# Lists of tokens for the experts, made chunk by chunk in the first stage; the bias row added by GpSimd

## The chip, the cores and the metric

One core of one Trainium2 chip. The metric is the device time of one execution in microseconds (us). The engines are TensorE (PE in the profile; PEld is its loading of weights), VectorE (DVE), ScalarE (ACT), GpSimd (POOL) and SyncE (SP), which here only issues transfers.

## What is computed

An attention and a mixture of eight experts, both on the same normalised x, and both added to x. B = 2, S = 2048, D = 512, 16 heads of 32, each expert 256 wide, two experts for each token.

```python
def reference(x, ...):
    xn = layernorm(x)
    q, k, v = heads(xn @ Wq + bq), heads(xn @ Wk + bk), heads(xn @ Wv + bv)
    scores = q @ k.T / sqrt(32) + slope[head] * distance[key]
    attn = softmax(where(causal, scores, lowest))
    a = (attn @ v) @ Wo + bo
    router_in = norm_w * xn * rsqrt(mean(xn * xn) + 1e-6)
    probs = softmax(router_in @ router_w.T)
    topw, topi = top_k(probs, 2); topw = topw / sum(topw)
    y = sum over the two experts e of topw * (silu(xn @ gate_w[e]) * (xn @ up_w[e])) @ down_w[e]
    return x + a + 4 * y
```

## The kernel before

Everything is fp32, and a product is mostly made of three products of halves: an fp32 number is split in a high half (ScalarE rounds it to fp32r) and a low half (VectorE or GpSimd subtracts the high one). The program is four stages, one behind the other, in which each engine has its own list of instructions in a fixed order and waits on semaphores.

**First stage**, `project()`, 0 to 333 us: eight chunks of 512 tokens (T = 4096). For each chunk TensorE runs eight tiles of q and k (`qk_tile`, g = 0 to 7, twelve matmuls each) and four of v (`v_tile`, j = 0 to 3), into a ring of four banks of `pj`; from g = 4 on it transposes the next chunk's x (`transpose_x`) ahead of each tile. ScalarE makes the high halves of q and k (`qk_hi`, L670) in four buffers, VectorE the low ones (`qk_low`, L765); SP stores both, and a buffer is free again when its store has landed. VectorE also makes the low halves of x (L760), and takes v with its bias (`keep_values`, L774); GpSimd makes the low halves of v (`v_low`, L621). The router is `router_rows` (eight matmuls into `pr`, L949, behind the eighth q/k tile), `take_rows` (VectorE, L780), `turn_logits` (four transposes, L956, behind the second v tile) and `route` (VectorE, at the chunk's end): the logits, their maxima and the indices, kept in `top_val` and `top_idx`. In the seventh and eighth chunk VectorE also takes maxima of the first head's scores (`take_maximum`), which TensorE makes among its tiles, three tiles ahead at most; `fold_maxima` and `maxima_rows` end them, and the first attention product waits for these rows. The last chunk has its router four tiles earlier. SP loads small inputs at the start, and clears `list_d`, a list in DRAM of (token, share) pairs for 71 tiles of 128 slots.

**Attention**, `attend()`, 333 to 1492 us: 32 heads in a fixed order of units: S (scores), M (maxima for the next head) and V (product with v). A unit's product with v is whole fp32 (`W`, L1532: two matmuls, no low half) or a pair of halves (`P`, L1535 and L1536, the low half made by GpSimd, L1173). The last head takes its units by `LAST_WHOLE`: 28 whole, six pairs. There VectorE also runs `place_tokens`, some 45 small operations among the units, with `count_tokens` (two fp32 matmuls) on TensorE ahead of S9: they find, from `top_idx`, the slot of each token in the list of its experts.

**Output**, `output()`, 1492 to 1606 us: 16 units of 256 tokens. SP loads sums and x, VectorE multiplies by the inverses (`context`, L1750), makes the low halves of the experts' weights (`weights_low`, L1759) and of the sums (`context_low`, L1755), and in `take(u)` adds the bias row to the rows of x (L1764) and then the product (L1769). TensorE multiplies by Wo (L1826). SP waits for `take(u)`, stores it, and goes on to the next loads. GpSimd scatters the 64 columns of pairs into `list_d` (L1708), loads the whole list (L1712), takes out the rows of the first five tiles (L1716), and fetches two of them (L1723).

**Experts**, `experts()`, 1606 to 1972 us: 71 tiles of 128 slots. It is not changed.

## Time and profile before

| | us |
|---|---|
| time, median of three runs (1971.75 to 1975.67) | 1973.87 |
| profiled execution | 1973.7 |
| its span | 1971.8 |
| TensorE busy | 1900.6 (96%) |
| VectorE busy | 1505.7 (76%) |
| ScalarE busy | 1395.7 (71%) |
| GpSimd busy | 1348.1 (68%) |

The profile is of one execution. A row of a timeline gives the start in us from the span's start, the duration, and in square brackets how long the engine had been idle and what released it; like instructions in a row are merged (x4), and matmuls overlap their neighbours, so that the distance of two starts says more than a duration. A row of waits gives who waited for whom, the total in us, how often, and the longest.

### The profile page before, as it was taken

The numbers are of one execution on the slowest core, as the hardware profiler recorded it, in microseconds if no ns is written. First come the engines' busy times: TensorE is split into PE (matmuls) and PEld (weight loads), VectorE is DVE, ScalarE is ACT, GpSimd is POOL, SyncE is SP. The second block draws the span as 40 slices with busy tenths as digits, with TensorE's granted clock in tenths as the row PEclk, the third lists the DMA queues.
The fourth block names the chain that finished last, engine by engine and source line by source line (L and its number), as shares of the span: only waits on it lengthen the run. The fifth ranks groups of instructions, "written<-read, shape, count | busy, mean of one in ns | idle before, by whom it ended". The sixth has DMA issues, their size and how long they took to land. (4 is left out here: it accounts for less than half of the span.)

```text
span 1971.8 us, 38992 instructions
## 1 busy us (share of the span) xinstructions
PE 1900.6 (96%) x8656; PEld 1427.3 (72%) x8657; DVE 1505.7 (76%) x3466; ACT 1395.7 (71%) x2728; POOL 1348.1 (68%) x1183
## 2 busy tenths in 40 slices
PE   7999999999999999999999999999998989999997
PEld 5787777677767777777677777777756667888885
DVE  5454566888988989889899898898966866666664
ACT  4333323898999989999999899998973225555554
POOL 4111113788988989889889898898947716666664
PEclk9999999999999999999999999999998999999999
DMA  8577758242242332423324224233225775555553
GB/s 268 192 263 258 275 174 284 74 106 71 68 110 61 93 84 62 114 62 78 99 62 103 72 66 111 62 94 83 62 72 171 232 240 96 105 105 106 108 102 65
DMA packets 119241, 242.13 MB, mean 123 GB/s; under 512 B 17632, under 2 KB 54368, under 8 KB 112896
## 3 DMA queue, kind: packets, MB, share of 16 engines
q1 hardware_dynamic: 101120, 205.84, 35.6%
q0 software_dynamic: 18080, 35.81, 9.4%
q8 instruction: 18, 0.29, 0.1%
q14 instruction: 23, 0.19, 0.0%
HBM read 139.28 MB, written 104.21 MB: 123 GB/s over the span
## 5 line engine op out<-in xcount | busy, mean ns | idle before, releaser
L1173 POOL TENSOR_TENSOR probs_lo<-probs,probs_hi 128x512 fp32r<-128x512 f32 x781 | 984.1, 1290 | 163.5 <-ACT probs L1208 161.6
L1207 ACT ACTIVATE probs_hi<-s_ps 128x512 fp32r<-128x512 f32 x905 | 602.1, 665 | 88.2 <-DVE s_ps L1280 83.2
L1208 ACT ACTIVATE probs<-s_ps 128x512 f32<-128x512 f32 x964 | 613.4, 670 | 10.4 <-DVE s_ps L1280 6.5
L1259 DVE TENSOR_REDUCE m_part<-m_ps 128x1 f32<-128x512 f32 x744 | 490.5, 684 | 9.7 <-PE m_ps L1500 5.8
L1516 PE MATMUL s_ps<-q_st,k_st 100*128 100x512 f32 (+3 forms) x880 | 328.6, 414 | 16.8 <-ACT probs L1208 11.7
L1500 PE MATMUL m_ps<-k_st,q_st 98*128 98x512 f32 (+2 forms) x840 | 281.6, 376 | 0.5 <-DVE m_part L1256 0.5
L1535 PE MATMUL o_ps<-probs_hi,v_split 128*96 128x512 f32 (+3 forms) x720 | 268.2, 382 | 1.7 <-POOL probs_lo L1173 1.7
L1256 DVE CUSTOM_DVE_ANT_0 m_ps<-m_ps,mask_row 128x128 f32<-128x128 f32 x496 | 241.7, 497 | 24.8 <-PE m_ps L1500 18.4
L1536 PE MATMUL o_ps<-probs_lo,v_split 128*96 128x512 f32 (+3 forms) x720 | 260.3, 364 | 0.0
L1516 PEld LDWEIGHTS s_ps<-q_st,k_st 100*128 100x128 f32 x880 | 162.0, 190 | 103.2 <-ACT probs L1208 38.3
L621 POOL TENSOR_TENSOR v_rows<-v_raw,v_rows 128x512 fp32r<-128x512 f32 x32 | 41.3, 1292 | 227.6 <-ACT v_rows L677 227.6
L1500 PEld LDWEIGHTS m_ps<-k_st,q_st 98*128 98x128 f32 x840 | 156.6, 190 | 50.9 <-issue 10.2
L1943 POOL DMA_INDIRECT out<-y,tile_rows x71 | 117.0, 1648 | 79.3 <-DMA out<-y,tile_rows 64.4
L1516 PE MATMUL s_ps<-q_last,k_last 100*128 100x512 f32 (+3 forms) x400 | 144.7, 402 | 5.1 <-ACT probs L1208 4.8
L1536 PEld LDWEIGHTS o_ps<-probs_lo,v_split 128*96 128x96 f32 x720 | 118.3, 164 | 37.7 <-issue 5.9
L1535 PEld LDWEIGHTS o_ps<-probs_hi,v_split 128*96 128x96 f32 x720 | 117.9, 164 | 29.5 <-issue 9.0
L1532 PE MATMUL o_ps<-probs,v_split 128*96 128x512 f32 (+3 forms) x320 | 138.1, 527 | 0.0
L1500 PE MATMUL m_ps<-k_last,q_last 98*128 98x512 f32 (+3 forms) x400 | 134.1, 376 | 0.0
L1280 DVE TENSOR_TENSOR s_ps<-s_ps,consts 128x256 f32<-128x256 f32 (+1 forms) x320 | 116.4, 381 | 14.1 <-PE s_ps L1516 11.5
L1535 PE MATMUL o_ps<-probs_hi,v_last 128*96 128x512 f32 (+3 forms) x340 | 125.7, 379 | 0.0
L1267 DVE TENSOR_TENSOR probs_lo<-s_ps,probs_hi 128x512 fp32r<-128x512 f32 x124 | 85.4, 689 | 50.3 <-ACT s_ps L1208 45.1
L1536 PE MATMUL o_ps<-probs_lo,v_last 128*96 128x512 f32 (+3 forms) x340 | 122.8, 364 | 0.0
(236 smaller groups left out, 3636.8 us busy)
## 6 DMA issues: line engine op xcount, KB each, us to landing
...
```

What stands on the lines that cost most here:

```text
L1173: nc.gpsimd.tensor_tensor(*low_operands(u), ALU.subtract).then_inc(lo_ready_pool, 1)
L1207: nc.scalar.activation(probs_hi[:, P_SLOT[u]], scores, ACT.Exp, scale=SCALE)
L1208: nc.scalar.activation(scores if kind == "Q" else probs[:, P_SLOT[u]], scores, ACT.Exp, scale=SCALE).then_inc(p_ready, 1)
L1256: V.tensor_tensor_reduce(scores, scores, mask_row[:, M_WIDE - w:], 1.0, NEG, ALU.add, ALU.max, top).then_inc(m_taken, 1)
L1259: V.tensor_reduce(top, scores, AX.X, ALU.max).then_inc(m_taken, 1)
L1280: V.tensor_tensor(blocks, blocks, t["consts"][:, 2:3, :].to_broadcast([P, len(at), P]), ALU.add).then_inc(s_masked, 1)
L1500: nc.tensor.matmul(m_ps[:, m % M_BUFS, 0:w], q_st[r][0:ROW_MAX, qt * P:(qt + 1) * P], k_st[r][0:ROW_MAX, k0:k0 + w], start=True, stop=True ...
L1516: last = nc.tensor.matmul(s_ps[:, S_BANK[u], at:at + w], k_st[r][0:ROWS, kt * P:(kt + 1) * P], q_st[r][0:ROWS, q0:q0 + w], start=True, sto ...
L1532: last = nc.tensor.matmul(dst, values.bitcast(F32), probs[here], start=(kt == 0), stop=True, skip_group_check=True)
L1535: nc.tensor.matmul(dst, values, probs_hi[here], start=(kt == 0), stop=True, skip_group_check=True)
L1536: last = nc.tensor.matmul(dst, values, probs_lo[here], start=False, stop=True, skip_group_check=True)
L1943: nc.gpsimd.indirect_dma_start(out=out, out_offset=bass.IndirectOffsetOnAxis(ap=rows[:, r:r + 1], axis=0), in_=y[:, p, :], in_offset=None, ...
```

## The change

The placing of tokens goes from the last head into the first stage. In each chunk the router's matmuls come ahead of the fifth q/k tile, its transposes ahead of the seventh, and `route` and the new `choose` (which expert is hot for which token) stand behind `qk_low(6)`. `count` (two fp32 matmuls of 40 columns) ahead of the second v tile counts the tokens ahead of each; `positions` turns the counts into slots; `list_tokens` (GpSimd) scatters the chunk's eight columns of pairs and waits for their landing. In the last chunk all that comes four tiles earlier, and `tiles_of_experts` makes the tables of tiles. Each expert has a region of its own in `list_d` (384 rows of 128 pairs), cleared by six transfers instead of one. At the start of attention GpSimd fetches the 71 used rows by one indirect transfer (`fetch_lists`), and in the last head TensorE turns them and `make_lists` makes the shares. The last head takes every second unit as a pair (17 whole, 17 pairs). In the output stage GpSimd has no scatters, and adds the bias row (`add_bias`); VectorE's `take` loses that addition.

The diff, cut to its core ("..." for what is left out):

```diff
 
...
+        def no_tokens():
+            for row in range(0, LIST_ROWS, NMT):
+                n = min(NMT, LIST_ROWS - row)
+                yield t["list_d"][row * P:(row + n) * P, :].rearrange("(p n) o -> p (n o)", p=P), t["no_pairs"][:, 0:2 * n]
 
...
-                             (t["list_d"].rearrange("(p n) o -> p (n o)", p=P), t["no_pairs"]),
+                             (pairs[:, :, :, :].rearrange("p a k c -> p (a k c)"), t["token_pairs"]),
+                             *no_tokens(),
...
+            def list_tokens(c, par):
+                pool.wait_ge(pos_ready, c + 1)
+                pool.sem_inc(held, 1)
+                for j in range(TPC):
+                    for n in range(TOP_K):
+                        at = TOP_K * j + n
+                        nc.gpsimd.indirect_dma_start(
+                            out=t["list_d"], out_offset=bass.IndirectOffsetOnAxis(ap=pos[par][:, at:at + 1], axis=0),
+                            in_=chunk_pairs[par][:, j, n, :], in_offset=None).then_inc(listed, 16)
+                pool.wait_ge(listed, 16 * TPC * TOP_K * (c + 1))
+                pool.sem_inc(pairs_used, 1)
...
                 for par in range(2):
                     for j in range(TPC):
                         v_low(2 * i + par, par, j)
+                    list_tokens(2 * i + par, par)
             for j in range(TPC):
                 v_low(NCH - 2, 0, j)
+            list_tokens(NCH - 2, 0)
 
             pool.wait_ge(pj_ready, NJ * (NCH - 1) + 1)
             for p in range(2):
                 pool.wait_ge(xn_stored[p], 16 * NCH // 2)
             for r in range(1, HEADS_RING):
                 ones(r)
+            list_tokens(NCH - 1, 1)
             for j in range(TPC):
                 v_low(NCH - 1, 1, j)
 
...
                 step(last)
-                nc.vector.tensor_copy(top_val[:, bass.ds(TPC * c, TPC), :], best[:, :, :])
-                step(nc.vector.tensor_copy(top_idx[:, bass.ds(TPC * c, TPC), :], best_at[:, :, :]))
...
+            def choose(c, par):
+                step(nc.vector.tensor_copy(idx_f[:, :, :], best_at[:, :, 0:TOP_K]))
+                step(nc.vector.tensor_tensor(hot[:, :, :, :].rearrange("p j k e -> p (j k) e"),
+                                             idx_f[:, :, :].rearrange("p j k -> p (j k)").unsqueeze(2).to_broadcast([P, TPC * TOP_K, E]),
+                                             numbers.unsqueeze(1).to_broadcast([P, TPC * TOP_K, E]), ALU.is_equal))
+                step(nc.vector.tensor_tensor(both[:, 0:TPC], hot[:, :, 0], hot[:, :, 1], ALU.add))
+                for j in range(TPC):
+                    last = nc.vector.tensor_tensor(ahead_of[:, j + 1], ahead_of[:, j], both[:, j], ALU.add)
+                    if j < TPC - 1:
+                        step(last)
+                last.then_inc(hot_ready, 1)
+                dve.wait_ge(pairs_used, c + 1)
+                nc.vector.tensor_copy(chunk_pairs[par][:, :, :, 0], pairs[:, bass.ds(TPC * c, TPC), :, 0])
+                for n in range(TOP_K):
+                    nc.vector.tensor_tensor(chunk_pairs[par][:, :, n, 1].bitcast(F32), best[:, :, 1 - n], best[:, :, n], ALU.subtract)
+            def positions(c, par, last=False):
+                dve.wait_ge(hot_ready, c + 1)
+                dve.wait_ge(counted, c + 1)
+                if last:
+                    nc.vector.tensor_scalar(padded_i[:, :], pr[:, HOT:HOT + E], float(P - 1), None, ALU.add)
+                step(nc.vector.tensor_tensor(base[:, :, :], pr[:, 0:HOT].rearrange("p (j e) -> p j e", j=TPC),
+                                             regions[:, :].unsqueeze(1).to_broadcast([P, TPC, E]), ALU.add))
+                nc.vector.tensor_copy(ahead_of[:, 0], ahead_of[:, TPC]).then_inc(ranked, 1)
+                for n in range(TOP_K):
+                    ins = nc.vector.tensor_tensor(hot[:, :, n], hot[:, :, n], base[:, :, :], ALU.mult)
+                step(ins)
+                step(nc.vector.tensor_reduce(pos_f[:, :], hot[:, :, :, :].rearrange("p j k e -> p (j k) e"), AX.X, ALU.add))
+                nc.vector.tensor_copy(pos[par][:, :], pos_f[:, :]).then_inc(pos_ready, 1)
...
+            def tiles_of_experts():
+                shift = P.bit_length() - 1
+                step(nc.vector.tensor_scalar(padded_i[:, :], padded_i[:, :], shift, shift, ALU.logical_shift_right,
+                                             ALU.logical_shift_left))
+                step(nc.vector.tensor_copy(padded[:, :], padded_i[:, :]))
+                step(nc.vector.tensor_tensor_scan(ends_e[:, :], t["ones"][:, 0:E], padded[:, :], 0.0, ALU.mult, ALU.add))
...
+                step(nc.vector.tensor_tensor(row_f[:, :], row_f[:, :], first_p[:, :], ALU.add))
+                step(nc.vector.tensor_copy(row_at[:, :], row_f[:, :]))
+                nc.vector.tensor_scalar(row_at[:, :], row_at[:, :], shift, None, ALU.logical_shift_right).then_inc(rows_placed, 1)
+                yield
...
             dve.sem_inc(x_loaded[0], 16)
             norm_stats(0, 0, first=True)
             normalise(0, 0)
...
                         mean_square(c + 1)
                     if ahead and g == G:
                         router_scale(c + 1, 1 - par)
-                    if last and g == G:
+                    if g == routed:
                         take_rows(c)
-                    if last and g == G + 3:
+                    if g == routed + 2:
                         route(c, par)
-                if not last:
-                    take_rows(c)
+                        choose(c, par)
+                    if last and g == G + 1:
+                        positions(c, par, last=True)
+                    if last and g > G + 1:
+                        next(pieces)
                 for j in range(TPC):
+                    if last:
+                        next(pieces)
                     beside(2 * G + j)
                     if last and j == 1:
                         fold_maxima()
                     if last and j == TPC - 1:
                         maxima_rows()
                     keep_values(c, j)
-                if not last:
-                    route(c, par)
+                    if not last and j == 1:
+                        positions(c, par)
+                if last:
+                    for _ in pieces:
+                        pass
...
                 pe.wait_ge(rw_ready, 1)
-                pe.wait_ge(r_used, c + 1)
+                pe.wait_ge(ranked, c + 1)
...
+            def count(c):
+                pe.wait_ge(r_used, c + 2)
+                pe.wait_ge(hot_ready, c + 1)
+                flat = "p j e -> p (j e)"
+                nc.tensor.matmul(pr[:, 0:HOT + E], t["ones"], ahead_of[:, :, :].rearrange(flat), start=True, stop=False)
+                nc.tensor.matmul(pr[:, 0:HOT + E], t["triu"], both[:, :, :].rearrange(flat), start=False, stop=True).then_inc(counted, 1)
...
+                routed = 0 if last else G
                 for g in range(2 * G):
                     if ahead and g >= G:
                         transpose_x(c + 1, 1 - par, g - G)
-                    if last and g == G:
+                    if g == routed:
                         router_rows(c, par)
-                    if last and g == G + 2:
+                    if g == routed + 2:
                         turn_logits(c)
+                    if last and g == G + 1:
+                        count(c)
                     qk_tile(c, par, g, first_maxima[g])
-                if not last:
-                    router_rows(c, par)
                 for j in range(TPC):
+                    if not last and j == 1:
+                        count(c)
                     if last and j == 2:
                         pe.wait_ge(m_taken, M_SLOTS)
                         nc.tensor.transpose(mp[0:QT, 0:P], m_max[:, :], ident).then_inc(m_scored, 1)
                     v_tile(c, par, j, first_maxima[2 * G + j])
-                    if not last and j == 1:
-                        turn_logits(c)
 
             with nc.tensor.Fori(0, NCH // 2 - 1) as i:
                 chunk(2 * i, 0, True)
                 chunk(2 * i + 1, 1, True)
             chunk(NCH - 2, 0, True, first_maxima=FIRST_MAXIMA[0])
...
+            def fetch_lists():
+                pool.wait_ge(rows_placed, 1)
+                nc.gpsimd.indirect_dma_start(out=tile_pairs[:, :, :].rearrange("p n c -> p (n c)"), out_offset=None,
+                                             in_=t["list_d"].rearrange("(r n) c -> r (n c)", n=P),
+                                             in_offset=bass.IndirectOffsetOnAxis(ap=t["row_at"][:, 0:1], axis=0)
+                                             ).then_inc(pairs_loaded, 16)
+                pool.wait_ge(pairs_loaded, 16)
+                nc.gpsimd.tensor_copy(tile_ids[:, :], tile_pairs[:, :, 0]).then_inc(ids_ready, 1)
+            fetch_lists()
             step_n(0, before=False)
             with nc.gpsimd.Fori(0, LOOPS) as i:
                 for k in range(1, HEADS_RING + 1):
...
+                act.wait_ge(leads_ready, 1)
+                nc.scalar.activation(of_size[:, :], size[:, :], ACT.Exp, scale=-1.0)
+                nc.scalar.activation(of_lead[:, :], lead[:, :], ACT.Exp, scale=-1.0).then_inc(leads_raised, 1)
 
...
-            def place_tokens():
...
+            def make_lists():
+                dve.wait_ge(pairs_turned, 1)
...
                         maxima_rows(n + 1)
                     if pieces and kind == "S":
-                        for _ in range((u >= 3) + (u >= 8) + (u >= 13)):
...
-            def count_tokens():
+            def turn_lists():
...
-                nc.tensor.matmul(m_ps[:, 0, 0:TT * E], t["triu"], hot2, start=True, stop=True)
-                nc.tensor.matmul(m_ps[:, 0, TT * E:2 * TT * E], t["ones"], hot2, start=True, stop=True).then_inc(counted, 1)
+                pe.wait_ge(ids_ready, 1)
+                nc.tensor.transpose(m_ps[:, 0, 0:P], tile_ids[:, :], ident)
+                nc.tensor.transpose(m_ps[:, 0, P:2 * P], tile_pairs[:, :, 1].bitcast(F32), ident).then_inc(pairs_turned, 1)
...
                     pe.wait_ge(st_loaded[r1], 16 * ST_DMAS * st_round)
                 for kind, u, back in ATTEND if maxima else LAST_ATTEND:
-                    if not maxima and (kind, u) == ("S", 9):
-                        count_tokens()
...
-            pool.wait_ge(tokens_placed, 1)
-            for a in range(TT):
-                for k in range(TOP_K):
-                    nc.gpsimd.indirect_dma_start(
...
-                        in_=pairs[:, a, k, :], in_offset=None).then_inc(listed, 16)
-            pool.wait_ge(listed, 16 * TT * TOP_K)
-            nc.gpsimd.dma_start(t["lists"][:, :, :].rearrange("p n c -> p (n c)"),
...
+            def take_tile_rows():
+                pool.wait_ge(lists_ready, 1)
+                for n in range(5):
+                    nc.gpsimd.tensor_copy(tile_rows[:, n:n + 1], t["lists"][:, n:n + 1, 0]).then_inc(rows_ready, 1)
+            def fetch(n):
                 pool.wait_ge(rows_ready, n + 1)
                 nc.gpsimd.indirect_dma_start(out=xg[n][:, :], out_offset=None, in_=t["xn_d"],
                                              in_offset=bass.IndirectOffsetOnAxis(ap=tile_rows[:, n:n + 1], axis=0)
                                              ).then_inc(xg_loaded[n], 16)
+            def add_bias(u):
+                r = u % X_RING
+                pool.wait_ge(x_loaded[r], 16 * (u // X_RING + 1))
+                nc.gpsimd.tensor_tensor(xb[:, r], xb[:, r], bo_row[:, :].unsqueeze(1).to_broadcast([P, TPU, D]),
+                                        ALU.add).then_inc(xb_ready, 1)
+            pool.wait_ge(bo_loaded, 16)
+            for u in range(NU):
+                add_bias(u)
+                if u == X_RING - 1:
+                    take_tile_rows()
+                if u == X_RING:
+                    pool.wait_ge(inv_stored, 64)
+                    fetch(0)
+            pool.wait_ge(inv_spread, NU // 2)
+            fetch(1)
 
...
-            act.wait_ge(tokens_placed, 1)
+            act.wait_ge(o_added, 2 + QCS * (NH - 1))
...
             def take(u):
                 r = u % X_RING
-                dve.wait_ge(x_loaded[r], 16 * (u // X_RING + 1))
-                V.tensor_tensor(xb[:, r], xb[:, r], bo_row[:, :].unsqueeze(1).to_broadcast([P, TPU, D]),
-                                ALU.add).then_inc(xb_ready, 1)
                 dve.wait_ge(projected, 2 + u + 1)
```

## Rows read from the trace of the kernel before

**Rows 1.** Busy time by stage: stretch, us, engines, PEclk, DMA share, GB/s.

```profile
0.00:333.00 333.00, 313.20 (x1416) 254.18 (x1418) 188.19 (x557) 109.94 (x212) 70.74 (x51) 1.00 0.72 244
...
1492.00:1606.00 114.00, 104.65 (x416) 77.97 (x414) 95.24 (x96) 31.40 (x32) 69.90 (x70) 0.97 0.74 234
1606.00:1972.00 366.00, 347.89 (x1704) 281.18 (x1704) 219.60 (x358) 199.34 (x355) 214.14 (x277) 0.98 0.53 106
```

**Rows 2.** Timeline of PE, fifth chunk: start us, us, engine, line, operation, tiles.

```profile
190.83 0.60 PE L899 MATMUL xt<-consts,xs 128*128 128x128 f32 x4
...
197.57 0.40 PE L949 MATMUL pr<-x_hi,rw 128*128 128x512 f32 x1
...
199.43 1.10 PE L929 MATMUL pj<-w_hi,x_hi 128*128 128x512 f32 x4
...
204.94 0.60 PE L956 MATMUL pr<-consts,logit_rows 128*128 128x128 f32 x4
205.30 1.18 PE L929 MATMUL pj<-w_hi,x_hi 128*128 128x512 f32 x4
```

**Rows 3.** Timeline of DVE in the fifth chunk.

```profile
191.78 0.75 DVE L765 SCALAR_TENSOR_TENSOR qk_lo<-pj,b_col,qk_hi 128x512 fp32r<-128x512 f32 x1 [4.23 <-ACT qk_hi L670]
192.45 0.17 DVE L723 RECIPROCAL rms<-rsd 128x4 f32<-128x4 f32 x1
...
193.54 0.69 DVE L760 TENSOR_TENSOR x_lo<-xt,x_hi 128x512 fp32r<-128x512 f32 x1
...
199.41 0.75 DVE L765 SCALAR_TENSOR_TENSOR qk_lo<-pj,b_col,qk_hi 128x512 fp32r<-128x512 f32 x1 [0.32 <-ACT qk_hi L670]
...
211.80 0.21 DVE L785 COPY halves<-pr 128x64 f32<-128x64 f32 x1
...
213.71 0.26 DVE L798 COPY top_val<-best 128x32 f32 x1
```

**Rows 4.** Timeline of PE in the last head.

```profile
1456.81 1.02 PE L1532 MATMUL o_ps<-probs,v_split 128*96 128x512 f32 x2
...
1458.76 1.02 PE L1532 MATMUL o_ps<-probs,v_split 128*96 128x512 f32 x2
...
1459.85 1.02 PE L1532 MATMUL o_ps<-probs,v_split 128*96 128x512 f32 x2
...
1476.60 0.40 PE L1535 MATMUL o_ps<-probs_hi,v_split 128*96 128x512 f32 x1
...
1477.30 1.02 PE L1532 MATMUL o_ps<-probs,v_split 128*96 128x512 f32 x2
...
1481.09 0.74 PE L1535 MATMUL o_ps<-probs_hi,v_split 128*96 128x512 f32 x1 [1.68 <-POOL probs_lo L1173]
```

**Rows 5.** Waits, first stage: who waited for whom, us, times, longest.

```profile
ACT qk_hi L670 <- DMA q_lo_d<-qk_lo: 59.1, 22, 5.6
```

**Rows 6.** Groups of POOL from the last head to the output stage's end.

```profile
L1708 POOL DMA_INDIRECT list_d<-pairs,slot x64 | 68.7, 1074 | 19.4 <-issue 19.4
```

**Rows 7.** Timeline of SP's queue at the start.

```profile
10.26 0.67 SPq L518 DMA_DIRECT2D list_d<-in_no_pairs  x1
```

**Rows 8.** Timeline of DVE at the start.

```profile
21.12 1.61 DVE L752 TENSOR_SCALAR ms<-ssq 128x4 f32<-128x4 f32 x1 [4.17 <-ACT squares L655]
```

**Rows 9.** Timeline of POOL at the start and at the first attention head.

```profile
18.13 4.57 POOL L590 TENSOR_TENSOR w_lo<-v_raw,w_hi 128x2048 fp32r<-128x2048 f32 x1
...
337.45 1.27 POOL L1173 TENSOR_TENSOR probs_lo<-probs,probs_hi 128x512 fp32r<-128x512 f32 x1 [1.20 <-ACT probs L1208]
```

**Rows 10.** Timeline of PE at the first attention head.

```profile
334.83 0.47 PE L1516 MATMUL s_ps<-q_st,k_st 100*128 100x512 f32 x1 [1.34 <-DMA q_st<-m_rows]
```

**Rows 11.** Waits of the output stage.

```profile
POOL lists L1712 <- DMA list_d<-pairs,slot: 4.2, 1, 4.2
```

**Rows 12.** Groups of DVE, output stage: count, busy us, mean ns, idle before, releaser.

```profile
L1764 DVE TENSOR_TENSOR xb<-xb,bo_row 128x1024 f32<-128x1024 f32 x16 | 20.0, 1247 | 0.3 <-DMA bo_row<-in_bo 0.3
...
L1750 DVE TENSOR_TENSOR sums<-sums,inv_ps 128x1024 f32<-128x1024 f32 x15 | 18.2, 1217 | 16.4 <-DMA sums<-ctx_d 16.4
```

290 lines of the change are left out of this document (109 added, 181 removed).

## The prediction, made before the changed kernel was run

> **What bounds the kernel now.** I read the busy times by stage first [rows 1]. In the first stage TensorE works 313.2 of 333.0 us, in the output stage 104.65 of 114.0, in the experts' stage 347.89 of 366.0: it bounds all three, and the reader is to see that VectorE has 95.24 of 114 us in the output stage, so that there it is a near second. The experts' stage is not touched. A gain can come from TensorE's idle 9.35 us in the output stage and from TensorE's own work in the last head; a loss comes wherever the new steps of the first stage, which hang on VectorE, put TensorE to waiting. So next I read, in one chunk, when TensorE reaches its steps [rows 2] and when VectorE reaches its own [rows 3], then the start, the end of the first stage, the last head and the output stage.
>
> The profiled execution took 1973.7 us (span 1971.8 and 1.9 around it), 0.2 below the median of 1973.87, so sums go on 1973.7. About 0.2%, 4 us, is what a measurement of this kernel can tell from no change.
>
> **The router, second to sixth chunk.** Work of TensorE moves and hardly grows: the eight router matmuls (1.86 us, 197.57 to 199.43) go from behind the eighth q/k tile to ahead of the fifth, the four transposes of the logits (0.36 us, 204.94 to 205.30) from behind the second v tile to ahead of the seventh q/k tile [rows 2]. New are two fp32 matmuls of 40 columns. The count of the last head, two of 256 columns, cost 0.86: the value product after it starts 1.95 us after the one before (1456.81 to 1458.76), the next 1.09 later [rows 4]. 40 of 256 columns are 0.13; I take 0.3 with its start.
>
> What matters is who comes late. In the chunk shown, VectorE reaches the fifth low half only at 191.78, having sat idle for 4.23 us [rows 3]: ScalarE, which makes the high half, waits for earlier halves to be stored (59.1 us in 22 waits over the stage [rows 5]). So that time is set by transfers and doesn't move with TensorE. Behind it stand the router's scale (192.45 to about 193.5: five operations in 1.09 with their gaps) and now the copy of the logits, 0.69 like the same shape at 193.54 [rows 3]: ready at 194.2. TensorE comes to the transposes of x ahead of the seventh tile at 190.83 + 1.86 = 192.7, leaves them at 193.05, and waits 1.1 us for that copy. The count then waits for the choice. VectorE has the seventh low half at 199.41 + 0.67 = 200.1; routing took 1.91 (211.80 to 213.71 [rows 3]); seven small operations at 0.22 (the five above) are 1.5: 203.5. TensorE's second v tile began at 205.30 - 0.36 - 2.75 = 202.2 (two tiles between 199.43 and 204.94 [rows 2]); with the moved transposes and the wait of 1.1, less the 0.25 that it formerly waited later, it comes to 203.4. The count ends at 203.9, the third v tile begins at 206.6 instead of 205.30: **+1.3**. The same working in the five chunks (second to sixth) gives 1.2, 1.1, 1.3, 1.3 and 2.7, together **+7.6**; -0.4 each if VectorE were in time (the formerly waited time back, less the count), 2.7 each if all were like the worst: -2 to +13.
>
> Hidden, I think: VectorE's positions (seven small operations, 1.5) after the second v tile, since four banks of products lie between it and TensorE; and GpSimd's eight scatters a chunk, 8 x (1.07 + 0.30) [rows 6] and a landing, behind the low halves of v: 11 to 15 us of a chunk's 38, on an engine that works 70.74 of 333 us [rows 1]. If the landing took a whole chunk, the copies of pairs two chunks on would wait; nothing near that is seen. In the eighth chunk the scatters stand ahead of the low halves of v; what that costs is in the bound of the first attention head below.
>
> **Start.** SP issues six more transfers ahead of the inputs of the router (0.6 to 0.7 us each [rows 7]), 3.9 us. Most is hidden: VectorE is held until 22.73 at a 128x4 operation that took 1.61 us instead of 0.17 [rows 3, 8], and GpSimd's 128x2048 subtraction ended at 18.13 + 4.57 = 22.70 [rows 9]. I take **+1.3** for what is left and the five constants, between 0 and 3.
>
> **Seventh and eighth chunk.** There VectorE also takes maxima of the first head, 0.69 each, and TensorE may score only two or three tiles ahead of it. Routing and choice, now in one piece, are 1.9 + 1.5 + 0.6 (copies of pairs) = 4.0; two scored tiles cover 1.4. The eighth chunk so loses 2.7, plus the count 0.3, the later fold of the maxima 0.35, and a piece of the tile table (three or four small operations, 0.65) ahead of the rows of maxima that the first attention product waits for (334.83, [1.34 <-DMA q_st<-m_rows], [rows 10]): **+4.0** (1 to 6). The seventh has fewer maxima: **+1.6** (0 to 4).
>
> **First attention head.** GpSimd now first fetches the lists: waits, issues an indirect transfer, waits for its landing, copies. An indirect issue is 1.07 + 0.30 [rows 6]; the landing is not seen here: between 1.9 and the 4.2 us that the last scatter kept GpSimd waiting [rows 11]. Behind it queue the low halves of the probabilities, the first at 337.45 after 1.20 us of idle [rows 9]. I take **+2.8**, 0 to 4.
>
> **Last head.** Eleven units go from one fp32 value product to a pair of halves. With its score product a whole one takes 1.09 (1458.76 to 1459.85), a pair 0.70 (1476.60 to 1477.30) [rows 4]: 11 x 0.39 = 4.3 less work, and the count's 0.86 for two transposes of 0.22. GpSimd has to make eleven low halves more, at 1.27 each [rows 9], in the 1.79 that one whole and one paired unit take TensorE: it follows, with little to spare, and ScalarE, which makes a second exponential for each, may not. The 45 small operations that VectorE loses here I cost at nothing: no wait of TensorE in these rows is for them. And the wait of 1.68 for a low half at 1481.09 [rows 4], behind GpSimd's long weight subtraction, grows by some 0.3. I take **-2.9** (-5 to +1).
>
> **Output stage.** VectorE loses 16 additions of 1247 ns, 20.0 us [rows 12]; GpSimd loses 64 scatters and gets the additions, at half of 4.57 for 128x2048 [rows 9], 2.3 us each, 37 in all, with room for them. VectorE's waits for `sums` (16.4 us in all [rows 12]) show a loop: a store of rows frees SP, SP loads sums, VectorE multiplies, two units a turn. Of a turn's two additions one lies in it: 8 x 1.25 = 10 us at most, and TensorE has 9.35 to give. Against it stands what the start showed: a VectorE operation that began beside a GpSimd addition with two inputs ended with it [rows 8, 9]. Three of VectorE's operations per unit have two inputs in SBUF; each may wait up to 2.3. I take 0.5 per unit, leaving 7 turns x 0.5 = -3.5, and at the start +2.7: GpSimd adds only when the bias row has landed, and 2.3 us is longer than 1.25. **-0.8** (-9 to +5).
>
> The Trainium skill ("SBUF — State Buffer", section "Who interferes with whom") says that a VectorE instruction with two SBUF inputs and a GpSimd instruction that reads SBUF exclude each other for the whole instruction. The trace agrees: 1.61 instead of 0.17, ended within 0.03 us of GpSimd's. By that rule alone the output stage would gain nothing from the move; rival (4) is how far it could go.
>
> **Sum.** 1.3 + 7.6 + 1.6 + 4.0 + 2.8 = 17.3; 17.3 - 2.9 - 0.8 = +13.6: 1973.7 + 13.6 = **1987.3 us**, 1979 to 1996 in its own range.
>
> **Rivals.**
> (1) VectorE is in time in the first stage. If the stores land about 1.1 us earlier in each chunk, the fifth low half comes before TensorE needs the logits; from there on there is only the count. Then five chunks give 5 x -0.4 = -2, start and seventh 0, the eighth +1, attention 0, last head -4.2, output -3.5: -8.7, 1965 us. For it: the output and last head have real idle time and less work. Against it: 22 store waits [rows 5]. Faster.
> (2) The gains and losses meet: half of 17.3, the last head's -2.9 and -5 of the output's loop: +0.8, about 1974.5 us. It wants no interference between GpSimd and VectorE in the output stage and a first stage half as sensitive.
> (3) The clock also falls. After the wait of 1.68 at 1481.09 the same matmul took 0.74 and 0.63, instead of 0.40 [rows 4], for 3.3 us: 1.6 lost. The waits of some 2.7 that I forecast in the sixth, seventh and eighth chunk and at the first attention head are longer: 4 x 1.6 = 6.4 more, 1993.7 us. Against it: a wait of 1.34 [rows 10] is no proof, and not every wait was followed by a slow stretch.
> (4) Interference in the output stage alone is so strong that each of 16 units loses a whole 1.2 against what it had: 1987.3 + 20 = 2007; it would need every GpSimd addition to start just ahead of a VectorE operation. Small.
>
> **Chances.** Forecast 0.48, (1) 0.22, (2) 0.14, (3) 0.12, (4) 0.04. So faster 0.22, same 0.14, slower 0.64. The range reaches to (1) and (3): 1965 to 1996, leaving out some 0.18.
>
> **What the profile will show.** Right: TensorE waits for the logits' copy ahead of the seventh tile and for the choice ahead of the second v tile, 1 to 1.5 us a chunk; the first attention product at about 349; GpSimd's first low half 2 to 4 us later beside it; in the last head 1.27 us GpSimd operations back to back; in the output stage VectorE's 128x1024 operations of 1.22 drawn out to 1.5 to 3 where a GpSimd addition of 2.3 runs. Wrong: the first attention product at or before 336, which makes (1); no drawn-out operation and turns shorter by 1.25 us, which makes the output's term -9; or a wait that stands in no term above, such as SP's stores behind the scatters of a chunk.

## The result, and the profile after

The changed kernel takes 2082.71 us (median of 8, 2079.1 to 2084.66; the span of the profiled execution 2076.7), the kernel before 1972.81 (median of 8, 1967.51 to 1977.99): **slower by 5.6%**, ratio 1.0556, 95% interval 1.054 to 1.0572. The sign was forecast, the size was not: 110 us instead of 13.6, and far outside the range of 1965 to 1996.

Six marks of TensorE, read from the first or last start of a tile's matmuls, say where it lies (us from the span's start; one trace of each kernel):

| mark | before | after | the stretch up to it, change | forecast |
|---|---|---|---|---|
| first attention product | 334.8 | 440.2 | **+105.4** | +14.5 |
| first product of the second head | 411.4 | 522.7 | +5.9 | +2.8 |
| last product of the last `q_last` head | 1408.5 | 1519.8 | 0.0 | 0 |
| first output product | 1492.8 | 1603.0 | -1.1 | -2.9 |
| first experts' product | 1608.6 | 1714.1 | -4.7 | -0.8 |
| end of the span | 1971.8 | 2076.7 | -0.6 | 0 |

So the case is the first stage. Its row of busy times (columns as in [rows 1]; to the first attention product):

```profile
0.00:440.20 440.20, 333.17 (x1449) 268.99 (x1451) 220.78 (x699) 112.33 (x215) 132.65 (x114) 0.89 0.75 186
```

333.17 us busy of 440.20, against 313.20 of 333.0 in [rows 1]: 107 us idle instead of some 20, and 20 more busy for a work that grew by some 2.4 (eight counts, by my estimate of 0.3). The granted clock's mean fell with it: 0.89 instead of 1.00.

The fifth chunk, the answers to [rows 2, 3]. TensorE's timeline of the changed kernel:

```profile
246.16 0.60 PE L1047 MATMUL xt<-consts,xs 128*128 128x128 f32 x4
260.98 1.12 PE L1104 MATMUL pr<-consts,logit_rows 128*128 128x128 f32 x4 [14.21 <-DVE logit_rows L832]
```

VectorE's, same stretch:

```profile
258.58 0.75 DVE L817 SCALAR_TENSOR_TENSOR qk_lo<-pj,b_col,qk_hi 128x512 fp32r<-128x512 f32 x1 [17.51 <-ACT qk_hi L722]
...
260.24 0.69 DVE L832 COPY logit_rows<-pr 128x512 f32<-128x512 f32 x1
```

ScalarE's:

```profile
257.86 0.69 ACT L722 ACTIVATE qk_hi<-pj,b_col 128x512 fp32r<-128x512 f32 x1 [17.75 <-DMA q_lo_d<-qk_lo]
```

The chain is the one of the forecast: the fifth low half waits for ScalarE, ScalarE for the store of an earlier low half, the copy of the logits stands behind it, and TensorE waits at the transposes. Only the wait is 14.21 us and not 1.1; in the second to seventh chunk it was 8.3 to 17.3, 77.4 in all with the 2.5 of the first, and the eighth had none. After it the four transposes took 1.12 instead of 0.60: the granted clock had fallen to 0.50, the lower of its two levels (1.2 GHz), while TensorE stood idle. The row of busy times of that wait (the last three columns clock, DMA share, GB/s):

```profile
255.00:261.00 6.00, 0.02 (x1) 0.02 (x1) 2.25 (x8) 1.27 (x3) 0.00 (x0) 0.50 0.68 193
```

Why is the store so late? SP's queue in that chunk, in the changed kernel:

```profile
229.66 0.38 SPq L563 DMA_DIRECT2D v_d<-v_rows  x1
230.08 1.39 SPq L580 DMA_DIRECT2D xn_d<-xs  x1
...
235.78 1.27 SPq L589 DMA_DIRECT2D q_lo_d<-qk_lo  x1
255.04 0.39 SPq L595 DMA_DIRECT2D xs<-in_x  x1
```

And in the kernel before:

```profile
176.13 0.38 SPq L526 DMA_DIRECT2D v_d<-v_rows  x1
176.55 2.32 SPq L543 DMA_DIRECT2D xn_d<-xs  x1
...
188.25 0.39 SPq L558 DMA_DIRECT2D xs<-in_x  x1
```

SP issues the load of the next x when xn_d has landed: 25.0 us after its issue, 11.7 before. The store that frees the buffer of the fifth high half is the one of the first low half: it went out at 235.78, behind v_d and xn_d, and released ScalarE only at 257.86. In the first ten of those 25 us GpSimd's timeline has the issues of the scatters, the first and last of eight:

```profile
229.78 0.99 POOL L667 DMA_INDIRECT list_d<-chunk_pairs,pos  x1 [0.15 <-issue]
...
238.79 0.97 POOL L667 DMA_INDIRECT list_d<-chunk_pairs,pos  x1 [0.30 <-issue]
```

And the rows of busy times in the changed kernel, from the issue of v_d to the landing of xn_d, and for the slowest five us in it in which TensorE still worked throughout (columns as in [rows 1]):

```profile
229.66:255.04 25.38, 17.11 (x80) 13.69 (x79) 7.09 (x22) 6.12 (x14) 7.84 (x8) 0.89 1.02 185
239.00:244.00 5.00, 5.00 (x25) 4.12 (x24) 1.42 (x3) 1.10 (x3) 0.76 (x1) 1.00 1.09 125
```

The same in the kernel before, from the issue of v_d to the landing of xn_d, and for the quickest five us in it:

```profile
176.13:188.25 12.12, 12.12 (x58) 9.84 (x57) 9.20 (x27) 6.05 (x14) 0.00 (x0) 1.00 0.98 370
181.00:186.00 5.00, 5.00 (x26) 4.05 (x25) 3.62 (x9) 3.94 (x10) 0.00 (x0) 1.00 1.06 403
```

The queues are as busy as before (1.02 and 0.98) and move 185 GB/s instead of 370; at the extremes 125 and 403.

### The profile page after: what moved, and what is told of

Read it like the earlier page. It is cut to its first block and busy times, and to the rows that moved or that the text cites. A ratio compares the mean times of both kernels' runs of the same rounds, so it can differ in the third digit from the quotient of the medians.

```text
span 2076.7 us, 39240 instructions
## 1 busy us (share of the span) xinstructions
PE 1915.0 (92%) x8686; PEld 1440.5 (69%) x8687; DVE 1514.7 (73%) x3550; ACT 1400.7 (67%) x2740; POOL 1398.1 (67%) x1211
## 5 line engine op out<-in xcount | busy, mean ns | idle before, releaser
L1311 POOL TENSOR_TENSOR probs_lo<-probs,probs_hi 128x512 fp32r<-128x512 f32 x792 | 999.4, 1297 | 147.4 <-ACT probs L1357 146.1
L1570 PE MATMUL o_ps<-probs_hi,v_split 128*96 128x512 f32 (+3 forms) x734 | 273.4, 382 | 8.5 <-issue 4.7
L1571 PE MATMUL o_ps<-probs_lo,v_split 128*96 128x512 f32 (+3 forms) x734 | 264.8, 364 | 0.0
L722 ACT ACTIVATE qk_hi<-pj,b_col 128x512 fp32r<-128x512 f32 x64 | 43.8, 686 | 221.7 <-DMA q_lo_d<-qk_lo 140.8
L1976 POOL DMA_INDIRECT out<-y,tile_rows x71 | 117.3, 1652 | 78.7 <-DMA out<-y,tile_rows 59.0
L817 DVE SCALAR_TENSOR_TENSOR qk_lo<-pj,b_col,qk_hi 128x512 fp32r<-128x512 f32 x64 | 47.7, 747 | 164.4 <-ACT qk_hi L722 164.4
L1567 PE MATMUL o_ps<-probs,v_split 128*96 128x512 f32 (+2 forms) x292 | 127.0, 529 | 0.0
## 6 DMA issues: line engine op xcount, KB each, us to landing
v_d<-v_rows SPq DMA_DIRECT2D x7, 3072.0 KB, 17.3
xn_d<-xs SPq DMA_DIRECT2D x8, 1024.0 KB, 23.4
```

The costliest lines, as they stand in the source:

```text
L1311: nc.gpsimd.tensor_tensor(*low_operands(u), ALU.subtract).then_inc(lo_ready_pool, 1)
L1567: last = nc.tensor.matmul(dst, values.bitcast(F32), probs[here], start=(kt == 0), stop=True, skip_group_check=True)
L1570: nc.tensor.matmul(dst, values, probs_hi[here], start=(kt == 0), stop=True, skip_group_check=True)
L1571: last = nc.tensor.matmul(dst, values, probs_lo[here], start=False, stop=True, skip_group_check=True)
L1976: nc.gpsimd.indirect_dma_start(out=out, out_offset=bass.IndirectOffsetOnAxis(ap=rows[:, r:r + 1], axis=0), in_=y[:, p, :], in_offset=None, ...
```

## The experiments

Two theories stood against each other. **Scatters**: eight scatters of 128 8-byte pairs, issued beside the stores of v and x, slow these. **Order**: TensorE, held at the logits in each chunk, delays its own stores. All numbers are of the first stage unless said otherwise; "first product" is the first attention product (before 334.8, after 440.2).

**Without scatters.** `list_tokens` issues nothing:

```diff
-                for j in range(TPC):
-                    for n in range(TOP_K):
...
-                            in_=chunk_pairs[par][:, j, n, :], in_offset=None).then_inc(listed, 16)
-                pool.wait_ge(listed, 16 * TPC * TOP_K * (c + 1))
```

> The changed kernel with list_tokens issuing no scatter at all (left out: the 64 scatters, so the lists stay empty and the experts work on the padding row). Theory S, the scatters: the eight scatters that go out beside the stores of v and x make these land 12 to 16 us later (v_d 17.3 instead of 9.4, xn_d 23.4 instead of 11.7), SP keeps the q stores back behind the landing of xn_d, and TensorE waits for the logits; then without them xn_d lands after about 12 us, the wait at the transposes of the logits is 1 to 2 us a chunk as I had forecast, and the first attention product comes at 340 to 352 instead of 440.2. Rival O, the order: TensorE, once held at the logits, delays its own stores in every chunk, scatters or not; then the first attention product stays later than 400 and xn_d still lands after 20 us or more.

Time 2000.0 us (ratio 1.0118, 1.0089 to 1.0148, with less work in it); first product 358.9.

Its issues of transfers (count, KB each, median us to landing):

```profile
v_d<-v_rows SPq DMA_DIRECT2D x7, 3072.0 KB, 10.1
...
xn_d<-xs SPq DMA_DIRECT2D x8, 1024.0 KB, 12.5
```

xn_d lands after 12.5 us (median of 8), the waits at the logits are 0.75 to 2.4 and 13.5 in all. So 81.3 us go with the scatters, and the order keeps **24.0**: more than the 5 to 17 expected of it, but no loop that feeds itself.

**Scatters alone**, added to the kernel before, with its own order:

```diff
+            def scatter(c):
+                for a in range(2 * TPC):
+                    nc.gpsimd.indirect_dma_start(
+                        out=t["dummy_d"], out_offset=bass.IndirectOffsetOnAxis(ap=pairs[:, a, 0, 0:1].bitcast(U32), axis=0),
+                        in_=pairs[:, a, 1, :], in_offset=None).then_inc(dummies, 16)
+                pool.wait_ge(dummies, 16 * 2 * TPC * (c + 1))
...
                         v_low(2 * i + par, par, j)
+                    scatter(2 * i + par)
...
```

> The kernel before with the suspected cost alone added: in the first seven chunks GpSimd issues eight scatters of 128 pairs behind its low halves of v, to neighbouring 8-byte places of a DRAM tensor that nobody reads, and waits for their landing. Complete otherwise; the router, the placing and all else are as before. Theory S: the stores land late as in the changed kernel (v_d after 15 us or more instead of 9.4, xn_d after 20 or more instead of 11.7); TensorE, which in the old order has some 7 us until it needs the fifth low half's bank of products, waits for the rest, 5 to 10 us a chunk, first attention product at 370 to 400. Rival: the scatters need the new order to do harm (their cost is TensorE's wait for the logits alone): first product at 335 to 345. Rival: dense scatters all into the same few kilobytes do more harm than the kernel's own: above 420.

Time 2058.47; first product 411.7: **+76.9** by scatters alone, more than the 35 to 65 expected, and short of the 420 of the last rival.

Its issues of transfers:

```profile
v_d<-v_rows SPq DMA_DIRECT2D x7, 3072.0 KB, 16.6
...
xn_d<-xs SPq DMA_DIRECT2D x8, 1024.0 KB, 21.9
...
dummy_d<-pairs POOLq DMA_INDIRECT x56, 12.8
```

TensorE's timeline, one row in one chunk:

```profile
139.12 1.11 PE L913 MATMUL xt<-consts,xs 128*128 128x128 f32 x4 [9.87 <-DVE x_lo L774]
```

v_d lands after 16.6 us, xn_d after 21.9, and TensorE waits 8 to 11 us a chunk in the second to sixth, at another place: the transposes of the next x. GpSimd's own time is not what delays the store of v: in each of the seven chunks its first low half of v waits for ScalarE, after an idle time of 6 to 34 us. 76.9 and 24.0 are 100.9 of the 105.4, so the two nearly add up.

**What it is in the scatters that costs.** Three runs change only how far apart neighbouring slots lie, by a factor on the slot numbers (and the list in DRAM is longer by the same factor):

```diff
-        list_d = dram("list_d", [LIST_ROWS * P, 2], I32)
+        list_d = dram("list_d", [8 * LIST_ROWS * P, 2], I32)
...
-                nc.vector.tensor_copy(pos[par][:, :], pos_f[:, :]).then_inc(pos_ready, 1)
+                nc.vector.tensor_scalar(pos[par][:, :], pos_f[:, :], 8.0, None, ALU.mult).then_inc(pos_ready, 1)
```

> The changed kernel with every slot number times eight, so that two neighbouring slots lie 64 bytes apart and not 8 (the DRAM list is eight times as large; what is read back as lists is not the list, so the experts get other tokens). Same number of scatters and writes, at the same time. Theory L, neighbours: the writes are slow because consecutive slots of one expert lie in the same few bytes and are written by several DMA engines at once; then the stores land as without scatters, the first attention product comes at 345 to 370. Theory N, number: each small write costs the same wherever it goes; then the first attention product stays at 435 to 445.

> The changed kernel with every slot number times four: neighbouring slots 32 bytes apart, between the kernel's own 8 (first attention product at 440.2) and the 64 and 512 of earlier runs (387.5 and 378.9); what is read back isn't the list. If the cost goes by how many slots share 64 bytes (8, then 2, then 1), a product at 390 to 405 and a landing of the scatters of 7 to 8 us; if 32 bytes are a unit of their own, 384 to 390 and 6.5 us as with 64; if it falls evenly with the distance, 410 to 430.

> The changed kernel with every slot number times 64: neighbouring slots 512 bytes apart (DRAM list 64 times as large; what is read back isn't the list). If it is only the neighbourhood within 64 bytes that costs, as with times eight: first attention product at 384 to 391, landing of the scatters 6 to 7 us. If more distance helps further, below 375 and a landing of 4 to 5 us. If a large list costs (more rows of the DRAM touched), above 395.

And one does half of the scatters, to the kernel's own slots:

```diff
-                    for n in range(TOP_K):
+                    for n in range(1):
...
```

> The changed kernel with only the first of each token's two pairs scattered, four scatters a chunk instead of eight (left out: the second expert of each token). Theory S with a cost by number: half the delay, the first attention product at 390 to 400, xn_d landing after 17 to 18 us. If any scatter at all costs the same (a switch between queues, or GpSimd's descriptors), it stays above 425; if delay and waits are not in proportion (slack is used up first), it comes below 375.

| bytes from slot to slot | scatters a chunk | first product | landing of scatters, v_d, xn_d (median us) | waits at the logits |
|---|---|---|---|---|
| 8 | 8 | 440.2 | 11.8, 17.3, 23.4 | 77.4 |
| 32 | 8 | 382.6 | 7.0, 11.2, 13.7 | 25.9 |
| 64 | 8 | 387.5 | 6.5, 10.8, 13.5 | 27.2 |
| 512 | 8 | 378.9 | 6.6, 10.8, 13.5 | 23.7 |
| 8, with gaps | 4 | 389.9 | 9.2, 14.6, 16.0 | 34.4 |
| none | 0 | 358.9 | -, 10.1, 12.5 | 13.5 |

The issues of transfers of the 64-byte run:

```profile
v_d<-v_rows SPq DMA_DIRECT2D x7, 3072.0 KB, 10.8
...
xn_d<-xs SPq DMA_DIRECT2D x8, 1024.0 KB, 13.5
...
list_d<-chunk_pairs,pos POOLq DMA_INDIRECT x64, 6.5
```

As many writes, at the same time, from the same queue: 32 bytes apart they cost 24 us over none, 8 bytes apart 81. Between 32 and 512 bytes the first products differ by 8.6 in no order, and the landings hardly. So it is the neighbourhood that makes more than half of the loss, and its effect ends somewhere between 8 and 32 bytes; "by the slots in 64 bytes" would have put 32 bytes later than 64. But the loss did not go with it, as the first of these expectations had it (345 to 370 at 64 bytes; it was 387.5): scatters far apart still cost 20 to 29 us, and the runs don't say why.

The half run is no clean test of number. Half of the scatters cost 31.0 of 81.3, less than in proportion, but an expert's slots are handed out in token order to first and second choices alike, so leaving out the second choices leaves gaps: neighbours then lie some 16 bytes apart (an estimate from the program). Number and distance changed together, and what the number alone is worth was not tested.

**The true list, 64 bytes apart.** A slot of a tile is renumbered, which the experts don't mind; two more operations add the three parts up into `pos_f`:

```diff
...
+                step(nc.vector.tensor_copy(pos_i[:, :], pos_f[:, :]))
+                nc.vector.tensor_scalar(parts[:, 0], pos_i[:, :], 28, 25, ALU.logical_shift_left, ALU.logical_shift_right)
+                nc.vector.tensor_scalar(parts[:, 1], pos_i[:, :], 25, 29, ALU.logical_shift_left, ALU.logical_shift_right)
+                step(nc.vector.tensor_scalar(parts[:, 2], pos_i[:, :], 7, 7, ALU.logical_shift_right, ALU.logical_shift_left))
...
```

> The changed kernel, complete, with the slots of a tile of 128 renumbered before the scatter: slot 16a+b of a tile goes to place 8b+a, so that neighbouring slots lie 64 bytes apart; the order within a tile doesn't matter to the experts. Six more small operations of VectorE a chunk. Theory L (neighbours 8 bytes apart are what slows the stores): as in the run with slots times eight, the first attention product at 385 to 392, the scatters' landing at 6 to 7 us instead of 11.8, the whole 2015 to 2032. Rival: that run was quicker because its lists, and so the experts' work, were others, or because a larger list lies in more of the DRAM; then the first product stays above 425 here.

Time 2030.13 (ratio 1.0263, 1.0224 to 1.0303), first product 388.7, landing of the scatters 7.7 (6 to 7 expected). With a complete kernel, too, in a list no longer than before, the distance takes 51.5 us off the first product.

**Another time for the scatters.**

```diff
...
+                    pool.wait_ge(pj_ready, NJ * c + 2 * G)
+                    list_tokens(c - 1, par)
                     for j in range(TPC):
-                        v_low(2 * i + par, par, j)
-                    list_tokens(2 * i + par, par)
...
+                        v_low(c, of, j)
+                    tokens_listed(c - 1)
...
```

> The changed kernel with the scatters of a chunk moved one chunk on: GpSimd issues them when the eighth q/k tile of the next chunk is done, ahead of its low halves of v, when the stores of v and x have landed; it waits for their landing behind these. The last two chunks' scatters stand together ahead of the last low halves of v, and the fetch of the lists waits for all. Nothing is left out. Theory S, that it is the meeting of scatters and stores: xn_d lands after 12 to 14 us, first attention product at 345 to 360, the whole time 1980 to 1995. Rival: scatters slow whatever transfers run beside them, then the stores of k and the load of x take it and the first attention product stays above 390, the whole above 2025.

Time 2021.54 (ratio 1.0227, 1.0198 to 1.0257), first product 379.0: neither theory's number. xn_d lands after 12.7 us, as the scatters' theory said. But GpSimd's eight scatters now stand ahead of its low halves of v and make the store of v late, and at the end sixteen stand ahead of the last ones. GpSimd's timeline in one chunk:

```profile
179.22 0.98 POOL L667 DMA_INDIRECT list_d<-chunk_pairs,pos  x1 [28.33 <-PE pj L1082]
...
188.14 0.97 POOL L667 DMA_INDIRECT list_d<-chunk_pairs,pos  x1 [0.30 <-issue]
189.14 5.03 POOL L658 TENSOR_TENSOR v_rows<-v_raw,v_rows 128x512 fp32r<-128x512 f32 x4
```

Ten us on GpSimd ahead of work that SP waits for: a chunk lasted 41.4 to 44.4 us (38.0 before).

**Is it SP's wait?** The load of x, with its wait for xn_d, goes behind the k stores:

```diff
-                    if load and g == 0:
+                    if load and g == 2 * G - 1:
```

> The changed kernel with one move in SP's list: the load of the next x but one, with its wait for the landing of xn_d, goes from behind the first q store of a chunk to behind the last k store. Complete. Theory SP: TensorE's wait for the logits comes from SP, which holds three q stores and all k stores back until xn_d has landed; freed of that, they go out behind the transfers already queued, the wait of 8 to 17 us at the transposes of the logits falls to 3 to 8, and the first attention product comes at 390 to 425. Rival T, the transfers themselves: the queues work in order, a q store issued early still lands only when v_d and xn_d have, and then nothing falls: first product at 432 to 448, waits as before (or later, as x comes later too).

Time 2092.88, first product 450.3. The rival holds (2.3 us above its 448): SP now issues the q stores at once, and they land no sooner.

SP's queue in one chunk:

```profile
124.46 0.38 SPq L563 DMA_DIRECT2D v_d<-v_rows  x1
...
130.39 1.30 SPq L589 DMA_DIRECT2D q_lo_d<-qk_lo  x1
...
138.62 0.66 SPq L589 DMA_DIRECT2D q_lo_d<-qk_lo  x1
```

TensorE's timeline in that chunk:

```profile
155.73 1.12 PE L1104 MATMUL pr<-consts,logit_rows 128*128 128x128 f32 x4 [14.11 <-DVE logit_rows L832]
```

ScalarE's, with the fifth high half:

```profile
152.60 0.69 ACT L722 ACTIVATE qk_hi<-pj,b_col 128x512 fp32r<-128x512 f32 x1 [17.68 <-DMA q_lo_d<-qk_lo]
```

The first low half's store went out at 130.39 and released ScalarE 22 us later; all four q stores were out at 138.62, and TensorE still waited 14.11 us, until 155.73. In the changed kernel that first store isn't held by SP either: it goes out ahead of SP's wait (235.78) and releases ScalarE 22 us later as well. The transfers themselves are slow; SP's wait in the queue doesn't cause this one.

**The order eased**, first with renumbered slots and scatters, then with neither:

```diff
-                    if g == routed + 2:
+                    if g == (2 if last else 2 * G - 1):
                         turn_logits(c)
...
-                    if not last and j == 1:
+                    if not last and j == TPC - 1:
                         count(c)
```

The same change of condition stands in VectorE's program (routing, `choose`, `positions`); the clears of the lists go behind the load of Wv, and `fetch_lists` behind the first head.

> The run with renumbered slots, and the first stage's order eased: transposes of the logits ahead of the eighth q/k tile instead of the seventh, routing and choice behind the eighth low half, count ahead of the fourth v tile and positions behind it; in the last chunk the tile table behind the rows of maxima; list clears behind the load of Wv instead of ahead of the router's inputs; no wait for landings in the last two chunks; the fetch of the lists behind the first attention head. Complete. Theory S with order: TensorE waits for the logits only where VectorE is late, so the scatters' remaining 28 us and the order's 24 shrink together: no wait over 1 us at the transposes of the logits, first attention product at 342 to 352, second head's first product 77 later instead of 82, the whole 1970 to 1985. Rival: the stores late by scatters hold TensorE at another place (the banks of products, the next chunk's x): then the first product stays above 365.

> The run with the eased order (transposes of the logits ahead of the eighth q/k tile, choice behind the eighth low half, count ahead of the fourth v tile, tables behind the rows of maxima, list clears behind Wv, fetch behind the first head), without the renumbering and without any scatter (left out: the 64 scatters, so the experts work on the padding row). Theory: of the 24.0 us that the order alone cost, the 13 of chunks two to six are TensorE's waits for the logits, which are gone here; first attention product at 341 to 350. With the renumbering and the scatters this order gave 387.9; if VectorE's waits for its own code at the loop's turn came from the scatters in the way, they are gone here too, and if they came from the longer loop alone they stay, with the first product above 370.

Without scatters: 1984.65, first product 350.2, no wait at the logits left: the order's 24.0 fall to 15.4. By the stores of v, the second to sixth chunk now cost nothing (190.7 us as before), the first 2.6; the seventh and eighth cost 5.7 and 7.2, more than in the old place (2.4 and 4.8). The second head's first product comes 76.9 later (76.6 before). With scatters: 2032.06 (ratio 1.0273, 1.0233 to 1.0313), first product 387.9, not 342 to 352. The waits went elsewhere, and one kind is VectorE's, for no engine or transfer of the program. Its timeline:

```profile
116.61 2.47 DVE L795 BATCH_NORM_STATS2 stats<-xs 128x6 f32<-128x512 f32 x4 [6.47 <-issue]
...
122.53 0.17 DVE L801 TENSOR_SCALAR ve<-mv 128x4 f32<-128x4 f32 x1 [3.03 <-issue]
```

The queues in that stretch (packets, MB, share of 16 engines):

```profile
q14 instruction: 4, 0.03, 0.7%
```

TensorE's timeline, behind it:

```profile
126.36 1.11 PE L1060 MATMUL xt<-consts,xs 128*128 128x128 f32 x4 [8.81 <-DVE xs L807]
```

This is the turn of the loop over two chunks: 6.47 and 3.03 us of idle "issue" while four packets of instructions move among the stores, and at the next turn 6.37 and 3.24. TensorE waits 8.8 and 8.9 us behind them, 17.7 of the 37.7 by which this run's first product is later than without scatters. The run with the true list, whose loop has the same added operations, had two such waits of 2.5. From 60 to 300 us the queue of instructions moved 13 packets in these two runs, and 2 or 3 in the kernel before, the changed kernel, the runs at 32, 64 and 512 bytes and the eased run without scatters, which have no such wait: scatters alone don't make it. The longer loop is what the two runs have in common; that VectorE waits for its instructions there is read from these rows, and a longer loop without scatters was not run.

**The last head and the output stage, undone.**

```diff
-LAST_WHOLE = [u for u in range(NS) if u % 2 == 0]
+LAST_WHOLE = [u for u in range(NS) if u not in (21, 23, 25, 27, 29, 30)]
```

The addition of the bias row goes back from `add_bias` on GpSimd to `take` on VectorE:

```diff
-                add_bias(u)
+                pool.wait_ge(x_loaded[u % X_RING], 16 * (u // X_RING + 1))
...
+                V.tensor_tensor(xb[:, r], xb[:, r], bo_row[:, :].unsqueeze(1).to_broadcast([P, TPU, D]),
+                                ALU.add).then_inc(xb_ready, 1)
...
```

> The changed kernel with two edits undone: the last head takes 28 whole units and six pairs as before, and in the output stage VectorE adds the bias row again (GpSimd only waits for x). Stages read by themselves: last head from the last product of the q_last heads to the first output product, 84.3 before and 83.2 changed; output from there to the first experts' product, 115.8 before and 111.1 changed. Theory B, the bias: VectorE's 16 additions of 1.25 were what made TensorE wait, output back at 114 to 117. Rival C, the scatters: what the output stage gained came from the 64 scatters and the list load that left GpSimd and the transfers; output stays at 110 to 112. Last head: 83.5 to 85 if the whole products cost what I had estimated; 82 or less if the pairs cost more than they save.

Time 2071.09. Last head 81.2 us (before 84.3, after 83.2), output 110.5 (115.8, 111.1). VectorE adds again, and the output stage keeps all of its gain. Its group there (columns as in [rows 12]):

```profile
L1802 DVE TENSOR_TENSOR xb<-xb,bo_row 128x1024 f32<-128x1024 f32 x16 | 19.5, 1219 | 0.5 <-DMA bo_row<-in_bo 0.5
```

So the net gain is not the bias's. What is left is the 64 scatters and the load of the list, which are gone from this stage in both; that is by exclusion, no run has them back alone. But the bias did something on the way. TensorE's waits in the stage (in all, how often, longest), in the kernel before, in the changed kernel and in this run:

```profile
PE out_ps L1826 <- ACT ctx_hi L1739: 8.9, 6, 3.2
PE out_ps L1859 <- ACT ctx_hi L1777: 6.4, 1, 6.4
PE out_ps L1864 <- ACT ctx_hi L1777: 5.2, 3, 3.2
```

I split the stage at the third group of matmuls that spread the inverses (`inv_ps`), behind the first units. Up to it the three take 24.7, 28.0 and 23.7 us, from it to the first experts' product 91.1, 83.1 and 86.8. From this run to the changed kernel the bias's move costs 4.3 at the start and gives 3.7 back in the loop, where units then come 12.5 us a pair without a wait: it cancels. In the other ten runs with the bias on GpSimd the parts are 26.7 to 27.7 and 83.1.

The last head has to be read with the granted clock. From the last value product of the head before to the first output product, in the kernel before, the changed kernel, the run with half of the scatters (the same program there as the changed kernel) and this run:

```profile
1416.11:1492.76 76.65, 72.71 (x278) 44.62 (x277) 49.15 (x130) 58.02 (x114) 44.81 (x35) 0.98 0.17 49
1527.34:1603.00 75.66, 67.25 (x276) 42.43 (x274) 43.00 (x89) 62.38 (x126) 55.83 (x42) 1.00 0.18 49
1474.52:1553.11 78.59, 70.28 (x276) 43.95 (x274) 43.00 (x89) 62.51 (x126) 55.73 (x42) 0.96 0.18 47
1519.93:1593.54 73.61, 70.35 (x277) 43.54 (x275) 39.66 (x89) 58.50 (x115) 41.43 (x31) 1.00 0.19 51
```

Eleven runs have the last head of the changed kernel: 75.6 and 75.7 us at a mean clock of 1.00, 77.0 to 77.3 at 0.98 (four), 78.4 to 78.7 at 0.96 (five). The old one took 76.7 and, in the run with scatters alone, 77.0, both at 0.98. So at equal clock the changed last head gains nothing, the eleven pairs cost 2.0 (75.7 against 73.6 at 1.00), and the placing that left is worth some 1.5 (3.0 from 76.7 to 73.6, less the 1.5 or so that lie between 0.98 and 1.00; an estimate, from one run).

## Why the prediction was wrong, point by point

- **The step that failed** is "Hidden, I think: ... GpSimd's eight scatters a chunk". They were costed by GpSimd's time alone, 11 to 15 us of a chunk on an idle engine. The issue was right, eight took 10 us; with the landing of the last, 11.8 us, it comes to 21, still on an idle engine. What they do to the transfers beside them was put at nothing, and it is 77 to 81 of the 105.4 us. The rows for it were there in part: [rows 6] show such scatters beside loads and stores in the output stage, but to slots placed 71 pairs (568 bytes) apart; the diff's slots are 8 bytes apart. I read the number of scatters in the diff and not their addresses, and I took the landing of 4.2 us [rows 11] for one that could be carried over: it was 11.8. The list of signs did name "SP's stores behind the scatters of a chunk" as a wait that would make the forecast wrong, but gave it no price and no chance.
- **The order** was the right mechanism with a term too small: 24.0 against 14.5. So the sign wasn't luck, the forecast's own mechanism makes the kernel slower (2000.0 us, ratio 1.0118, without scatters). By the stores of v of the run without scatters: first chunk +4.1 (65.5 instead of 61.4; I said 1.3, and left out that the first chunk waits for its logits like the others), second to sixth +12.8 (7.6; waits of 1.7 to 2.4 instead of 1.1), seventh +2.4 (1.6), eighth and the way to the first product +4.8 (4.0). Easing it took back all of the 12.8, where TensorE had waited for the logits, and made the last two chunks longer: 8.7 in all.
- **The start**: the six clears and the constants, for which I took 1.3, cost nothing that the rows show: the transposes of the second chunk's x came at 31.82 in the run without scatters and at 32.07 before. TensorE had waited 2.9 for that x (0.8 before). The first chunk's 4.1 lie behind: a wait of 2.2 at the logits, and a mean granted clock of 0.88 from 31.8 to 45.5 (1.00 before).
- **First head**: +5.9, I said 2.8 and 0 to 4. GpSimd's wait for the fetch's landing alone was 5.55 us. But the runs don't settle it: with the fetch in the same place the first head took between 74.9 (slots 64 bytes apart) and 83.1 (no scatters), with the fetch behind it 76.9 (no scatters) and 83.0. The mean clock in it differs too, from 0.87 to 0.93.
- **Last head**: -1.1, I said -2.9, and at equal clock it is nothing. TensorE did save work (67.25 us busy instead of 72.71, part of it by the clock), but it was idle 8.4 us instead of 3.9: waits for ScalarE and GpSimd took the saving back. The wait behind GpSimd's long subtraction, 1.68 in [rows 4], became 2.50. TensorE's timeline there:

```profile
1592.46 0.47 PE L1570 MATMUL o_ps<-probs_hi,v_split 128*96 128x512 f32 x1 [2.50 <-POOL probs_lo L1311]
```

- **Output**: -4.7, I said -0.8. The two parts of the bias came much as forecast: -3.7 in the loop (I said -3.5) and +4.3 at the start (+2.7). What I had put at nothing is GpSimd's loss of 64 scatters and of the list's load: by exclusion some 5.3 us (115.8 to 110.5). In the loop units come in pairs 12.5 us apart, TensorE without a wait. Its timeline, the first product of two pairs:

```profile
1632.12 2.13 PE L1859 MATMUL out_ps<-wo_hi,ctx_hi 128*128 128x512 f32 x8
...
1644.64 2.13 PE L1859 MATMUL out_ps<-wo_hi,ctx_hi 128*128 128x512 f32 x8
```

  So the additions held the loop for the smaller half of its waits, and that gain went at the start again.
- **Interference of GpSimd and VectorE** (rival 4) is there, but the two seldom met. VectorE's timeline:

```profile
1618.03 1.69 DVE L1810 CAST inv_hi<-inv 128x256 fp32r<-128x256 f32 x1
```

GpSimd's:

```profile
1612.56 7.02 POOL L1751 TENSOR_TENSOR xb<-xb,bo_row 128x1024 f32<-128x1024 f32 x3 [11.41 <-DMA bo_row<-in_bo]
```

  A cast of 0.38 took 1.69, held until GpSimd's three additions ended at 1619.58. But the operations with two inputs of 128x1024 kept their 1.22 us, as their groups show:

```profile
L1797 DVE TENSOR_TENSOR gu_lo<-gu_raw,gu_hi 128x1024 fp32r<-128x1024 f32 x16 | 19.5, 1218 | 0.0
L1793 DVE TENSOR_TENSOR ctx_lo<-sums,ctx_hi 128x1024 fp32r<-128x1024 f32 x15 | 18.4, 1225 | 0.1
```

  They and the additions of 2.4 passed each other by: of 28 such operations between the first and the last addition one met an addition, and that addition took 2.87 us instead of 2.40. VectorE's and GpSimd's timeline:

```profile
1686.79 1.23 DVE L1793 TENSOR_TENSOR ctx_lo<-sums,ctx_hi 128x1024 fp32r<-128x1024 f32 x1
1687.42 2.87 POOL L1751 TENSOR_TENSOR xb<-xb,bo_row 128x1024 f32<-128x1024 f32 x1 [3.11 <-DMA xb<-in_x]
```

  The operations that did lie beside additions, the multiplications by the inverses and the additions of the product, have one of their inputs in PSUM and kept their times (1.22 and 1.29). So of the three operations per unit that I counted with two inputs in SBUF there are two, and the 0.5 us per unit that I took for them isn't in the rows; that the loop's -3.5 came so close has some luck in it.

  The Trainium skill ("SBUF — State Buffer", section "Who interferes with whom") lists casts among what can take the ports that VectorE and GpSimd share, and this cast agrees (1.69 us instead of 0.38). The 1.61 us that I set beside its rule on two SBUF inputs [rows 8] is likewise of an operation with one; the pair at 1686.79 bears on that rule, and agrees (2.87 instead of 2.40).
- **The rivals**: (1) asks for stores that land earlier; xn_d landed 12 us later. (2) asks for a first stage half as sensitive; without scatters it was more sensitive than forecast (24.0 against 14.5). (3), the lower clock, came in as a part: TensorE's busy time in the first stage grew by 20 us. No rival had the transfers slower.
